# How the row copies of layer 2 are shared out between VectorE and ScalarE in a two-layer graph convolution

## The edit

Only the constant that says where ScalarE's share of `pick_t` begins is changed for layer 2, and made one number for each chunk of a turn. VectorE copies from `dve_from` = 128, 0, 128 up to it, ScalarE from it to 512.

| rows copied in layer 2, c = 0, 1, 2 | before | after |
|---|---|---|
| VectorE | 152, 280, 152 | 192, 192, 192 |
| ScalarE | 232, 232, 232 | 192, 320, 192 |

```diff
-ACT_FROM = [272, 280]
+ACT_FROM = [[272, 272, 272], [320, 192, 320]]
...
                                 if u == tg:
                                     pe.wait_ge(ph.picked_by_dve, k + 1)
-                                if u == FROM + ph.act_from // P:
+                                if u == FROM + ph.act_from[c] // P:
                                     pe.wait_ge(ph.picked_by_act, k + 1)
...
-                            parts = batches(ph.act_from, PICKS * P)
+                            parts = batches(ph.act_from[c], PICKS * P)
...
-                    return batches(ph.dve_from[c], ph.act_from)
+                    return batches(ph.dve_from[c], ph.act_from[c])
```

More of the change, by code:

```diff
@@ L111 @@
 assert P * EPP == E and CHUNKS * T == EPP and LEFT > 0 and len(BANK_OF) == NQ and T % 4 == 1
-assert P % LOADED == 0 and all(a % LOADED == 0 for a in ACT_FROM)
+assert P % LOADED == 0 and all(a % LOADED == 0 for a in sum(ACT_FROM, []))
 def build(nc, x, src, dst, edge_attr, w_msg, w_edge, w_root, bias, out):
@@ L246, in __init__ @@
                 s.dve_from = [(tg - FROM) * P for tg in s.tg]
-                assert all(first < s.act_from for first in s.dve_from)
+                assert all(first < last for first, last in zip(s.dve_from, s.act_from))
                 s.attr_loaded, s.ids_loaded = sems(name + "_attr_loaded", RING), sems(name + "_ids_loaded", RING)
```

## The program it belongs to

```python
def _egnn_conv(x, src, dst, edge_attr, W_msg, W_edge, W_root, b):
    msg = x[src] @ W_msg + edge_attr @ W_edge
    agg = jax.ops.segment_max(msg, dst, num_segments=x.shape[0])
    agg = jnp.where(jnp.isneginf(agg), 0.0, agg)
    return agg + x @ W_root + b

h = jnp.maximum(_layernorm(x, axis=-1), 0.0)
c1 = leaky_relu(_egnn_conv(h, src, dst, edge_attr, W1_msg, W1_edge, W1_root, b1))
c2 = leaky_relu(_egnn_conv(c1, src, dst, edge_attr, W2_msg, W2_edge, W2_root, b2))
return x + c2
```

## The kernel as it stood

| | |
|---|---|
| median of 3 runs | 7501.39 us (7501.31 to 7503.46) |
| profiled execution, its own time | 7504.05 us |
| its span | 7502.1 us |
| busy PE / PEld | 4326.6 us (58%) / 2802.3 us (37%) |
| busy DVE | 5442.4 us (73%) |
| busy ACT | 5991.1 us (80%) |
| busy POOL | 5411.6 us (72%) |
| chain that ended last | DVE 58%, issue 21%, DVEq 14%, PE 3%, POOL 3%, DMA 1% |

### Profiler output for the unedited kernel

How to read it: one execution, slowest core, us unless ns; L and a number is a source line. 1 busy time by engine, 2 the same in 40 slices (tenths; PEclk the granted TensorE clock), 3 DMA queues, 4 the chain that set the end, 5 groups by cost and what they waited for, 6 DMA issues and landing times.

```text
span 7502.1 us, 173950 instructions
## 1 busy us (share of the span) xinstructions
PE 4326.6 (58%) x13948; PEld 2802.3 (37%) x13948; DVE 5442.4 (73%) x49252; ACT 5991.1 (80%) x59198; POOL 5411.6 (72%) x5725
## 2 busy tenths in 40 slices
PE   5666666666666666666755555555555555555554
PEld 4443444444444444444633233333232333333333
DVE  6888888888888888888266666666666666666663
ACT  5888888888888888887388887788888878888880
POOL 5777777777777777777677776777777667776776
PEclk8666666666667666667566666666666666666665
DMA  3333333333333333333233333333333333333333
GB/s 109 102 96 101 103 102 95 102 102 100 96 102 102 98 97 102 100 95 106 78 95 95 93 97 93 97 94 96 95 91 91 100 90 100 91 100 91 91 100 112
DMA packets 434203, 731.39 MB, mean 97 GB/s; under 512 B 264944, under 2 KB 277828, under 8 KB 400884
## 3 DMA queue, kind: packets, MB, share of 16 engines
q1 hardware_dynamic: 241528, 423.22, 17.3%
q0 software_dynamic: 181600, 279.30, 15.2%
q10 hardware_dynamic: 9756, 17.95, 0.8%
HBM read 397.99 MB, written 322.05 MB: 96 GB/s over the span
## 4 chain that ended last, share of the span: by engine, by line
DVE 58%; issue 21%; DVEq 14%; PE 3%; POOL 3%; DMA 1%; POOLq 0%; ACT 0%; SPq 0%; ACTq 0%
DVE pick_t L284 35%; DVE run L1055 18%; DVEq L276 13%; DVE hot L1008 4%; POOL node_in L473 2%; PE bank L600 1%; POOL rows L441 1%; PE bank L603 1%; DVE hot L1004 1%; DMA node_in<-run_rows,end_ids 1%; PE bank L518 1%; DVEq L88 0%; DVE hist L1047 0%; DVE feat_t L1070 0%; DVEq L1071 0%
## 5 line engine op out<-in xcount | busy, mean ns | idle before, releaser
L441 POOL DMA_INDIRECT rows<-msg_table,ids x5471 | 5183.4, 947 | 1946.5 <-issue 1630.3
L284 ACT COPY pick_t<-feat_t 96x1 f32 x58056 | 5636.1, 187 | 659.3 <-issue 634.9
L284 DVE COPY pick_t<-feat_t 96x1 f32 x41656 | 2998.1, 141 | 1190.1 <-issue 1165.9
L600 PE MATMUL bank<-w_blocks,attr_t 128*128 128x384 f32 (+1 forms) x3500 | 1953.7, 651 | 2986.4 <-DVE run L1055 2948.3
L600 PEld LDWEIGHTS bank<-w_blocks,attr_t 128*128 128x128 f32 (+1 forms) x3500 | 804.4, 261 | 3823.7 <-DVE run L1055 3488.5
L1055 DVE SCALAR_TENSOR_TENSOR run<-run,pen,bank 128x96 f32<-128x96 f32 x6250 | 1901.6, 304 | 365.4 <-PE bank L603 239.5
L603 PE MATMUL bank<-rows,ident 128*128 128x384 f32 (+1 forms) x3008 | 1508.4, 592 | 0.0
L603 PEld LDWEIGHTS bank<-rows,ident 128*128 128x128 f32 x3008 | 761.3, 253 | 623.7 <-issue 406.6
L1004 DVE TENSOR_TENSOR hot<-iota_bank,node_p 128x1125 bf16<-128x1125 f32 x375 | 462.4, 1233 | 0.0
L610 PE MATMUL bank<-w_msg,pick_t 96*128 96x96 f32 x1558 | 423.8, 408 | 0.0
L766 ACT COPY attr_t<-turn_a 128x512 f32<-128x512 f32 x250 | 145.0, 580 | 339.1 <-PE turn_a L575 338.4
(11 more groups left out here) (98 smaller groups left out, 1043.3 us busy)
## 6 DMA issues: line engine op xcount, KB each, us to landing
run_rows<-run SPq DMA_DIRECT2D x248, 1200.0 KB
attr<-in_edge_attr SPq DMA_DIRECT2D x250, 400.0 KB
rows<-msg_table,ids POOLq DMA_INDIRECT x5471, 2.4
msg_table<-msg_out ACTq DMA_DIRECT2D x40, 234.4 KB
out<-msg_out ACTq DMA_DIRECT2D x20, 234.4 KB
rows<-in_x SPq DMA_DIRECT2D x20, 210.0 KB
msg_out<-in_x SPq DMA_DIRECT2D x20, 210.0 KB
ids<-in_src SPq DMA_DIRECT2D x250, 12.5 KB
```

The costliest lines, as they stand in the source:

```text
L284: ins = copy(pick_t[:, c, at + n:at + n + 1], feat_bytes[:, bass.ds(address - feat_at, 4)].bitcast(F32))
L441: pool.indirect_dma_start(out=rows[:, c, t * D:(t + 1) * D], out_offset=None, in_=table, in_offset=bass.IndirectOffsetOnAxis(ap=ids[:, c, ...
L600: pe.matmul(to, attr_t[0:n * DE, c, g * P:(g + 1) * P], w_blocks[layer][0:n * DE, 0:n * D], start=True, stop=False)
```

## Timing with the edit

The kernel now needs 2.3% less time.

| | before | after |
|---|---|---|
| median | 7501.39 us | 7331.26 us (7330.65 to 7333.1) |
| ratio | | 0.9773, 95% interval 0.9756 to 0.979 |
| span of the profiled execution | 7502.1 us | 7328.7 us |

The account below looks back on a forecast made before the run. The prediction took VectorE to set layer 2's pace; 0.9, 0.5 and 0.3 us saved make 1.7 us a turn, times 41.7 turns 70 us, so 7,432 us, range 7,400 to 7,465.

Parts of the forecast that it names:

- VectorE bounds layer 2: In layer 2, VectorE, always copying or issuing between its columns, sets the pace of about 88 us a turn.
- Eight copies fewer a turn, 0.9 us: In a turn of layer 2, 8 of VectorE's 584 copies go to ScalarE; at 0.107 us each, 0.9 us saved.
- Half a microsecond a turn from the wait for TensorE behind the rush of bare columns: After six columns without copies, VectorE waits 1.36 us for TensorE before the next chunk; 0.5 us of it saved.
- Pairing batches with bare columns, put at 0.3 us a turn: In layer 2, columns that sat bare share their issue gaps with a batch, estimated from the spacing at 0.3 us.
- ScalarE carries the uneven chunks: ScalarE's chunk of 320 copies (34.9 us) runs one chunk ahead of TensorE and is paid back by two short ones.
- The slow outcome: ScalarE's lead is not enough: a turn takes 93.5 us instead of 87.9, about 7,735 us; slower by over 0.2%: 0.06.

## Review

### Why the forecast was right in direction and too small

**The cause of the measured outcome.** VectorE sets the pace of layer 2. Between the columns of the running maximum it copies rows in batches of eight, and the change lets nearly every batch stand alone beside a column. Before, 35 batches in one chunk of a turn shared 25 columns, while 12 columns of the other two chunks stood bare. A first batch beside a column costs VectorE 0.64 us (0.98 us from column to column against 0.34 us for a bare column), a second one 0.89 us (1.87 us against 0.98). With the even shares alone, and all 584 copies a turn still on VectorE, the kernel took 7377.6 us, 124.5 us of the 170.1 us. With the change's own copies and shares, but two batches beside every other column, it took 7887.1 us.

The forecast gave the change 1.7 us in each turn of three chunks: 0.9 us for eight copies fewer on VectorE, 0.5 us from a shorter wait for TensorE, and 0.3 us for columns that no longer stand bare. Measured were 170.1 / 41.7 = 4.1 us a turn.

**VectorE bounds layer 2 (right).** The time followed the order and number of VectorE's copies, down and up, although ScalarE had the higher busy share before (80% against 73% over the whole kernel) and was given more copies. The Trainium skill says under "Perfetto Trace Analysis", section "Identifying the Most-Contended Engine", that for VectorE and ScalarE the engine with the highest occupancy is the one to optimize first. Here the measurement decides otherwise: in 1,000 us ScalarE still waited 71.6 us for TensorE and 29.9 us for VectorE, and VectorE's gaps were mostly its own issue time.

**Eight copies fewer a turn, 0.9 us (right).** Alone, with the loop's code kept in a harmless place, they gave 30.8 us, or 0.74 us in each of 41.7 turns.

**Half a microsecond a turn from the wait for TensorE behind the rush of bare columns (too small).** In the turns read, the idle time at the start of the third chunk fell from 1.36 to 0.51 us, and at the start of the second, for which the forecast saved nothing, from 0.85 to 0.44 us: 1.3 us together. The second one is not the bare columns' doing alone: with fewer copies and nothing else changed it was 0.50 us as well. Spreading the batches of the two light chunks over all columns, with nothing else changed, shortened the third chunk's wait in the same way and gave only 15.2 us, 0.36 us a turn, as the bare columns among the batches made the batches dearer.

**Pairing batches with bare columns, put at 0.3 us a turn (the step that failed).** The mechanism was named and its size guessed, though the trace of the kernel before had both prices. Ten batches moved from second place to a bare column are 10 x (0.89 - 0.64) = 2.5 us a turn, eight times the guess. The sum then comes out: 2.5 us, 0.64 us for the batch that is gone and 1.3 us at the starts are 4.4 us, and the two turns read differ by 4.42 us.

**ScalarE carries the uneven chunks (right).** Its chunk of 320 copies was absorbed, and it still waits 1.4 us a turn for TensorE. The slow outcome that was held against this, each turn at 93.5 us and 7,735 us in all, did not come.

### What to carry to other kernels

When a full engine alternates two kinds of short instructions, count how many stand in each order, and price each order from the spacing in the trace; equal chunk totals with a different order differed by 556 us here. Shift unevenness to an engine that runs a whole chunk ahead, away from the one whose work is interleaved column by column. After this change GpSimd waits for other engines only 1.3 us in a turn and ScalarE 3.6 us, so by these waits relieving VectorE alone has little left to give unless GpSimd and then ScalarE are relieved too. And before a small gain or loss is believed in a loop of many hundred instructions, compare the idle time behind the branch back in both traces: here it hid a gain of 31 us behind a loss of 158 us.

### What was not expected of the hardware

The gap ahead of a batch of copies depends on what ran before it: in the lines read mostly 0.18 to 0.20 us behind a single column, 0.30 or 0.31 us behind another batch, 0.34 us behind two columns.

The branch back cost far more or less with the place of the code. With VectorE copying 152, 272 and 152 rows in the three chunks it stood 8.35 us idle around the branch in the turn read, and the kernel took 7628.6 us; nine instructions ahead of the loop, run once, brought 4.73 us and 7470.1 us. The Trainium skill says under "Runtime: NRT & Kernel Launch", section "Instruction fetch mechanics", that a taken branch whose target is not in the two pages held forces a fetch of the target page before execution goes on. A stand of 2.79 us right behind the branch, ended by no semaphore, agrees with that. The same section calls the crossing from one page to the next mostly hidden; the second stand of 4.53 us, a few instructions behind the branch, would not be hidden if it is such a crossing. That it is one was not shown, only that moving the code removes it. During the two stands the profile has three transfers on the queue for instructions, but it doesn't say for which engine (queues from 5662.8 to 5671.5 us: packets, MB, share):

```profile
q14 instruction: 3, 0.02, 0.7%
```
